# A down product of five matmuls per page, and part sums of the last eight tiles made on TensorE

**Profiler page.** One profiled execution on the slowest core, in us unless ns is written; L12 is line 12 of the kernel. 1 busy time (PEld: TensorE's weight loads), 2 busy tenths in 40 slices (PEclk: granted clock), 3 DMA queues, 4 the chain that ended last, 5 costly groups with the idle time before them and its releaser, 6 DMA issues. The chain is left out here.

```text
span 2578.9 us, 49993 instructions
## 1 busy us (share of the span) xinstructions
PE 2418.3 (94%) x16944; PEld 2246.0 (87%) x16944; DVE 1800.7 (70%) x5081; ACT 1487.7 (58%) x3693; POOL 1137.7 (44%) x1414
## 2 busy tenths in 40 slices
PE   6999999999999999999999999999997899999993
PEld 6999999889898988888898889888987899889993
DVE  5776767776777777777777767767776755666665
ACT  3555555565555555565655555556554666666663
POOL 3333333335353534344444444343534655566443
PEclk9999999999999999999999999999999999999997
DMA  3422303022120202120111121111102755777765
GB/s 99 143 75 83 128 22 133 19 81 67 34 70 28 72 24 81 60 72 30 66 49 59 36 89 65 36 63 33 58 21 96 231 167 159 220 209 216 195 188 155
DMA packets 161781, 240.59 MB, mean 93 GB/s; under 512 B 48240, under 2 KB 122496, under 8 KB 161024
## 3 DMA queue, kind: packets, MB, share of 16 engines
q1 hardware_dynamic: 137184, 178.34, 22.5%
q0 software_dynamic: 24352, 59.05, 7.1%
HBM read 144.74 MB, written 96.07 MB: 93 GB/s over the span
## 5 line engine op out<-in xcount | busy, mean ns | idle before, releaser
L780 POOL TENSOR_SCALAR prob<-prob,rtotal 128x1024 f32<-128x1024 f32 (+7 forms) x512 | 384.8, 752 | 1091.8 <-DVE rtotal L979 1089.6
L1028 DVE TENSOR_TENSOR pTl<-ps_t,pTh 128x512 fp32r<-128x512 f32 (+3 forms) x768 | 410.4, 553 | 142.1 <-ACT pTh L905 139.4
L851 ACT ACTIVATE prob<-ps_s,least 128x1024 f32<-128x1024 f32 (+7 forms) x512 | 378.3, 739 | 144.7 <-DVE least L974 143.7
L905 ACT ACTIVATE pTh<-ps_t 128x512 fp32r<-128x512 f32 (+3 forms) x768 | 348.7, 490 | 79.4 <-PE ps_t L1169 79.2
L974 DVE CUSTOM_DVE_ANT_0 ps_s<-ps_s,mask 128x1024 f32<-128x1024 f32 (+7 forms) x512 | 387.1, 756 | 8.3 <-PE ps_s L1120 8.0
L1169 PE MATMUL ps_t<-ident,prob 128*128 128x128 f32 x2304 | 345.5, 276 | 33.3 <-DVE lg L249 13.8
L1132 PE MATMUL ps_w<-pTh,vh 128*128 128x256 f32 (+1 forms) x1280 | 354.7, 277 | 14.0 <-DVE pTl L1028 10.8
L1132 PE MATMUL ps_w<-pTh,vl 128*128 128x256 f32 (+1 forms) x1280 | 360.2, 281 | 0.0
L1132 PE MATMUL ps_w<-pTl,vh 128*128 128x256 f32 (+1 forms) x1280 | 358.5, 280 | 0.0
L1169 PEld LDWEIGHTS ps_t<-ident,prob 128*128 128x128 f32 x2304 | 261.8, 141 | 70.3 <-POOL prob L780 27.5
L1442 POOL DMA_INDIRECT parts<-acc,tags x224 | 221.5, 989 | 209.9 <-ACT acc L1501 182.9
(11 more groups left out here) (212 smaller groups left out, 6015.3 us busy)
## 6 DMA issues: line engine op xcount, KB each, us to landing
sorted<-in_blank SPq DMA_DIRECT2D x8, 3626.0 KB, 14.2
copies<-res SPq DMA_DIRECT2D x32, 768.0 KB
shared<-parts SPq DMA_DIRECT2D x24, 768.0 KB
shared<-in_wqk SPq DMA_DIRECT2D x64, 256.0 KB, 3.5
xs<-sorted SPq DMA_DIRECT2D x112, 128.0 KB
acc<-sorted SPq DMA_DIRECT2D x112, 128.0 KB
shared<-in_both SPq DMA_DIRECT2D x16, 608.0 KB, 5.1
shared<-in_wv SPq DMA_DIRECT2D x32, 256.0 KB, 3.9
```

Source lines behind the costliest of these rows:

```text
L780: pool.tensor_scalar(e, e, rtotal[:, r % 4:r % 4 + 1], 1.0, ALU.mult, ALU.mult).then_inc(prob_ok, 1)
L851: act.activation(probs(r, nb * n).rearrange("p (b n) -> p b n", b=nb), ps_s[:, r % 2, 0:nb, 0:n], ACT.Exp, bias=least[:, r % 4:r % 4 + 1], ...
L905: act.activation(turned(0, s, 4 * n, nb)[:, :, half * P:(half + 1) * P], src, ACT.Copy).then_inc(tr_hi, 1)
L1028: dve.tensor_tensor(lo, src, hi.bitcast(F32), ALU.subtract).then_inc(tr_lo, 1)
```

**Old kernel.**

| what | value |
|---|---|
| time, median of 3 runs | 2580.25 us (2578.08 to 2583.59) |
| profiled execution: its own time / span | 2580.72 us / 2578.9 us |
| TensorE matmul busy | 2418.3 us (94%) |
| TensorE weight load busy | 2246.0 us (87%) |
| VectorE busy | 1800.7 us (70%) |
| ScalarE busy | 1487.7 us (58%) |
| GpSimd busy | 1137.7 us (44%) |

**Computes.**

```python
x = L0_attn_query                                  # (4, 1024, 256)
x = x + layernorm(attention(layernorm(x)))         # 16 heads of 128, causal
x = x + layernorm(experts(layernorm(x)))

def experts(h):                                    # h: 4096 tokens x 256
    scores = softmax(h @ gate_w.T)                 # 16 experts
    topk_w, topk_idx = top_k(scores, 6)
    for e in range(16):
        out = (silu(h @ w_gate[e].T) * (h @ w_up[e].T)) @ w_down[e].T   # 176 hidden
        y = y + cw[:, e:e+1] * out                 # cw: topk_w where e was chosen, else 0
    return y
```

**Change tried.** The hidden rows are kept 256 columns wide; columns 128 to 175 are copied by GpSimd to columns 192 to 239. The second transpose is then 128 columns wide and waits for that copy, and the second piece of the transposed hidden rows holds the same 48 rows twice. The second piece of the down weights is stored twice as well, its high part in partitions 0 to 63 and its low part in partitions 64 to 127, so that one matmul makes both passes of the high hidden part: five matmuls are left. The split of the weights is shared out anew: GpSimd makes the low part of the first down piece and of the second gate and up piece, VectorE that of the first gate and up piece and of half the partitions of the second down piece. In the last eight tiles VectorE adds parts 3 to 5 to parts 0 to 2 as before; the three sums are then added in PSUM by three matmuls with the identity, and the statistics and the normalization read PSUM.

```diff
@@ -1236,8 +1236,10 @@
         with ExitStack() as over:
             late = [over.enter_context(nc.sbuf_tensor(f"late{j}", [P, 4, TOPK, D], F32)) for j in range(2)]
         wgu = [sb(f"wgu{z}", [P, E, C, F2], F32R) for z in "hl"]
-        wdn = [sb(f"wdn{z}", [P, E, 2, D], F32R) for z in "hl"]
+        wdn = sb("wdn", [P, E, 2, D], F32R)
+        wdn_lo = sb("wdn_lo", [P, E, D], F32R)
         RAW = C * F2 + 2 * D
+        HALF = P // 2
         raw = [shared[:, j * RAW:(j + 1) * RAW] for j in range(3)]
         raw_gu = [shared[:, j * RAW:j * RAW + C * F2].rearrange("p (c f) -> p c f", c=C) for j in range(3)]
         raw_dn = [shared[:, j * RAW + C * F2:(j + 1) * RAW].rearrange("p (c d) -> p c d", c=2) for j in range(3)]
@@ -1249,7 +1251,7 @@
         xs = [xs_low[:, n] for n in range(4)] + [acc[:, n] for n in range(4, 8)]
         tags = sb("tags", [P, 16, ROW - D])
         xT = [sb(f"e_xT{z}", [P, 2, C, P], F32R) for z in "hl"]
-        hid = sb("hid", [P, 2, F])
+        hid = sb("hid", [P, 2, 2 * P])
         hT = [sb(f"hT{z}", [P, 2, 2, P], F32R) for z in "hl"]
         y = acc[:, 0:4]
 
@@ -1348,6 +1355,10 @@
 
             return [(g, t - first) for g, first in enumerate(PAIR) if 12 <= t - first < 24]
 
+        def tail_bank(c):
+
+            return (ps_gu, ps_m)[c // 2 % 2][:, c % 2, 0:D]
+
         def in_use(t, ahead):
 
             return 0 <= t + ahead < pages
@@ -1361,7 +1372,8 @@
             def weight_load(e):
                 if e > 2:
                     sp.wait_ge(gu_lo, e - 2)
-                    sp.wait_ge(dn_lo, e - 2)
+                    sp.wait_ge(dn_last, e - 2)
+                    sp.wait_ge(gu_last, e - 2)
                 sp.dma_start(raw[e % 3], both_d[e]).then_inc(w_in[e % 3], DMA)
 
             def page_load(n):
@@ -1434,7 +1446,13 @@
                 if 0 <= t + 4 < E:
                     e = t + 4
                     pool.wait_ge(dn_hi, e + 1)
-                    pool.tensor_tensor(wdn[1][:, e], raw_dn[e % 3], wdn[0][:, e].bitcast(F32), ALU.subtract).then_inc(dn_lo, 1)
+                    pool.tensor_tensor(wdn_lo[:, e], raw_dn[e % 3][:, 0], wdn[:, e, 0].bitcast(F32), ALU.subtract).then_inc(dn_lo, 1)
+                    pool.wait_ge(gu_hi, e + 1)
+                    pool.tensor_tensor(wgu[1][:, e, 1], raw_gu[e % 3][:, 1], wgu[0][:, e, 1].bitcast(F32), ALU.subtract).then_inc(gu_last, 1)
+                if in_use(t, 1):
+                    n = t + 1
+                    pool.wait_ge(h_ok, n + 2)
+                    pool.tensor_copy(hid[:, n % 2, P + HALF:P + HALF + F - P], hid[:, n % 2, P:F]).then_inc(h_twice, 1)
                 if in_use(t, -1):
                     n = t - 1
                     pool.wait_ge(y_ok, n + 1)
@@ -1489,8 +1507,10 @@
                     act.activation(wgu[0][:, e], raw_gu[e % 3], ACT.Copy).then_inc(gu_hi, 1)
                 if in_use(t, 2):
                     n = t + 2
+                    if n == 0:
+                        act.wait_ge(h_ok, 1)
                     act.wait_ge(gu_ps, n + 1)
-                    act.activation(hid[:, n % 2], ps_gu[:, n % 2, 0:F], ACT.Silu).then_inc(silu_ok, 1)
+                    act.activation(hid[:, n % 2, 0:F], ps_gu[:, n % 2, 0:F], ACT.Silu).then_inc(silu_ok, 1)
                 if in_use(t, -1):
                     n = t - 1
                     act.wait_ge(y_ps, n + 1)
@@ -1519,13 +1539,12 @@
                 act.activation(c_rstd[:], c_var[:], ACT.Exp, scale=-0.5).then_inc(t_ln, 1)
                 act.wait_ge(t_step, 2 * h + 2)
                 for j in range(2):
-                    a = late[h // 2][:, h % 2 * 2 + j, 0]
-                    act.activation(a, a, ACT.Identity, bias=c_bias[:, j:j + 1], scale=c_rstd[:, j:j + 1]).then_inc(t_apply, 1)
+                    act.activation(late[h // 2][:, h % 2 * 2 + j, 0], tail_bank(2 * h + j), ACT.Identity, bias=c_bias[:, j:j + 1], scale=c_rstd[:, j:j + 1]).then_inc(t_apply, 1)
 
         @block.vector
         def _(dve):
             dve.sem_inc(m_out, 2)
-            dve.memset(bank_h[:], 0.0).then_inc(h_ok, 1)
+            dve.memset(hid[:], 0.0).then_inc(h_ok, 1)
             dve.wait_ge(zeroed, 1)
             route.restart(dve, BASE, early)
 
@@ -1602,14 +1621,16 @@
                 if 0 <= t + 4 < E:
                     e = t + 4
                     dve.wait_ge(w_in[e % 3], (e // 3 + 1) * DMA)
-                    dve.tensor_copy(wdn[0][:, e], raw_dn[e % 3]).then_inc(dn_hi, 1)
+                    dve.tensor_copy(wdn[:, e], raw_dn[e % 3]).then_inc(dn_hi, 1)
                     dve.wait_ge(gu_hi, e + 1)
-                    dve.tensor_tensor(wgu[1][:, e], raw_gu[e % 3], wgu[0][:, e].bitcast(F32), ALU.subtract).then_inc(gu_lo, 1)
+                    dve.tensor_tensor(wgu[1][:, e, 0], raw_gu[e % 3][:, 0], wgu[0][:, e, 0].bitcast(F32), ALU.subtract).then_inc(gu_lo, 1)
+                    dve.wait_ge(dn_hi, e + 1)
+                    dve.tensor_tensor(wdn[HALF:, e, 1], raw_dn[e % 3][HALF:, 1], wdn[HALF:, e, 1].bitcast(F32), ALU.subtract).then_inc(dn_last, 1)
                 gap(t, 3)
                 if in_use(t, 2):
                     n = t + 2
                     dve.wait_ge(silu_ok, n + 1)
-                    a = hid[:, n % 2]
+                    a = hid[:, n % 2, 0:F]
                     dve.tensor_tensor(a, ps_gu[:, n % 2, F:F2], a, ALU.mult).then_inc(h_ok, 1)
                 gap(t, 4)
                 for u, o in units_at(t):
@@ -1626,19 +1647,30 @@
                     words = owner[0:1, 1 + first:1 + first + count]
                     dve.tensor_scalar(words, words, 0, E - 1, ALU.max, ALU.min).then_inc(owner_ok, 1)
 
-            def tail_sum(h, j):
-
-                c = 2 * h + j
-                a = late[h // 2][:, h % 2 * 2 + j]
+            def tail_add(c):
+
+                a = late[c // 4][:, c % 4]
                 dve.wait_ge(late_in[c], DMA)
                 half = a[:, 0:3].rearrange("p k d -> p (k d)")
-                dve.tensor_tensor(half, half, a[:, 3:6].rearrange("p k d -> p (k d)"), ALU.add).then_inc(t_sum, 1)
-                dve.wait_ge(t_sum, 4 * c + 1)
-                dve.tensor_tensor(a[:, 0], a[:, 0], a[:, 1], ALU.add).then_inc(t_sum, 1)
-                dve.wait_ge(t_sum, 4 * c + 2)
-                dve.tensor_tensor(a[:, 0], a[:, 0], a[:, 2], ALU.add).then_inc(t_sum, 1)
-                dve.wait_ge(t_sum, 4 * c + 3)
-                dve.bn_stats(c_stats[:, j], a[:, 0]).then_inc(t_sum, 1)
+                dve.tensor_tensor(half, half, a[:, 3:6].rearrange("p k d -> p (k d)"), ALU.add).then_inc(t_add, 1)
+
+            def tail_stats(c):
+
+                dve.wait_ge(t_ps, c + 1)
+                if c > 1:
+                    dve.wait_ge(t_step, c // 2 * 2 - 1)
+                dve.bn_stats(c_stats[:, c % 2], tail_bank(c)).then_inc(t_stat, 1)
+
+            def tail_mean(h):
+
+                dve.wait_ge(t_stat, 2 * h + 2)
+                if h:
+                    dve.wait_ge(t_step, 2 * h)
+                else:
+                    dve.wait_ge(c_apply, 24)
+                for j in range(2):
+                    last = dve.bn_aggr(c_mv[:, j], c_stats[:, j])
+                last.then_inc(t_step, 1)
 
             def tail_shift(h):
 
@@ -1647,17 +1679,16 @@
                     dve.wait_ge(t_apply, 2 * h)
                 dve.scalar_tensor_tensor(out=c_bias[:], in0=c_mv[:, :, 0], scalar=-1.0, in1=c_rstd[:], op0=ALU.mult, op1=ALU.mult).then_inc(t_step, 1)
 
-            for h in range(4):
-                tail_sum(h, 0)
-                if h:
-                    tail_shift(h - 1)
-                tail_sum(h, 1)
-                dve.wait_ge(t_sum, 8 * h + 8)
-                if h == 0:
-                    dve.wait_ge(c_apply, 24)
-                for j in range(2):
-                    last = dve.bn_aggr(c_mv[:, j], c_stats[:, j])
-                last.then_inc(t_step, 1)
+            for c in range(8):
+                tail_add(c)
+                if c:
+                    tail_stats(c - 1)
+                if c > 1 and c % 2 == 0:
+                    tail_mean(c // 2 - 1)
+                if c > 1 and c % 2:
+                    tail_shift(c // 2 - 1)
+            tail_stats(7)
+            tail_mean(3)
             tail_shift(3)
 
         @block.tensor
@@ -1686,10 +1717,9 @@
                     pe.wait_ge(h_ok, t + 2)
                     if t:
                         pe.wait_ge(h_lo, t)
-                    for c in range(2):
-                        rows = min(P, F - c * P)
-                        last = pe.transpose(ps_h[0:rows, c], hid[:, t % 2, c * P:c * P + rows], ident[:])
-                    last.then_inc(h_t, 1)
+                    pe.transpose(ps_h[:, 0], hid[:, t % 2, 0:P], ident[:])
+                    pe.wait_ge(h_twice, t + 1)
+                    pe.transpose(ps_h[:, 1], hid[:, t % 2, P:], ident[:]).then_inc(h_t, 1)
                 if in_use(t, 3):
                     n = t + 3
                     pe.wait_ge(xs_in[n % 8], (n // 8 + 1) * 2 * DMA)
@@ -1705,6 +1735,7 @@
```

(36 more changed lines are left out.)

**After the run.** Run time went up by 3.6%.

The changed kernel takes 2672.78 us (2671.07 to 2674.4, four runs) against 2580.42 us: 92 us slower, ratio 1.0357 with a 95% interval of 1.0339 to 1.0375. The forecast was slower, at 2595 us; the measured time lies far above its range.

A forecast was written before the change was run, and what follows sets the result against it. TensorE was taken to bound the page loop, with GpSimd's copy now in it; -7 (pages without sends) + 35 (sends) - 12 (absorbed) + 3 (weights) - 4 (tail) = +15 us, giving 2595 us, range 2568 to 2616.

The forecast's parts named there:

- One matmul less would free about 19 us on TensorE: Page loop, 224 pages: one down matmul less saves 26 us; the wider second transpose takes some back, leaving about 19 us.
- the 0.03 us per page that the prediction takes off for the wider transpose: Page loop, TensorE: the wider second transpose takes some 0.03 us per page back from the 26 us saved.
- The copy puts GpSimd into TensorE's loop: Page loop: GpSimd's copy for page t+2 stands behind the scatter of page t-1, so TensorE, formerly running ahead, now waits.
- 12 us in slots without a send: Page loop, slots without a send: the copy leaves no slack, so only 7 us of TensorE's 19 us gain is expected.
- 35 us in those with one: Slots with sends: 30 consecutive ones stretch from about 2.2 to 2.8 us, 18 us; 18 in every second slot cost 17 us.
- less 12 us because other stalls would absorb it: Slots with sends: some 12 us of the added cost taken back, because other stalls after the sends are then partly absorbed.
- More GpSimd work with the weights, 3 us: Weight slots: with more work on GpSimd they cost about 3 us.
- The tail, 4 us of gain: Last eight tiles: VectorE loses two additions per tile, 7 us; float32 matmuls and a longer last link leave about 4 us gain.
- The strongest way to the other side: Page loop: GpSimd's lag stays mostly inside existing stalls, TensorE's 19 us and the tail's 4 us show; about 2563 us.

**Why the prediction was right in direction and wrong in size.**

Two causes made the kernel 92 us slower. The larger is the new copy of 48 columns on GpSimd, which TensorE's second transpose waits for: moved to VectorE, with nothing else changed, it gives back 56 us (2672.78 to 2616.61), and 72 us (2641.68 to 2569.64) where the fifth matmul had full rows already. The other is that the fifth matmul takes 64 of the 128 rows: over all rows it gives back 31 us with the copy on GpSimd (2672.78 to 2641.68) and 47 us with the copy on VectorE (2616.61 to 2569.64). With both undone the kernel is 14 us faster than before (2569.64 against 2583.46, ratio 0.995, 0.9933 to 0.9966).

- **One matmul less would free about 19 us on TensorE: wrong.** This is the step that failed outright. It counted matmuls and priced each by the distance of 0.115 us between neighbours, without asking whether the last one, with another number of rows, keeps that distance. It does not: from the fourth down matmul to the next transpose TensorE took 0.52 us where 0.23 is normal, 0.29 us per page, or 65 us if no other wait hid any of it in the 224 pages. The kernel before the change with only its last down matmul cut to 64 rows took 2635.08 us, 52 us more, with the same matmul count; its slots from page 32 to 42, where little else waits, went from 2.11 to 2.44 us. With three adjacent matmuls on 64 rows it took 2632.19 us, so the price is for the change of row count, not for each short matmul. With full rows, and the copy on VectorE, the gain was there: the same slots took 2.00 us against 2.11 before. That is about the whole matmul; the 0.03 us per page that the prediction takes off for the wider transpose show in no run.

The Trainium skill, "TensorE: Matmul & The Clock Gate", Part 3, The mechanism, says that weight loads overlap running matmuls only when their row groups differ, and its section Step-by-step: what each phase is for lets a load go ahead too when it goes to the background weight buffer. The first rule does not hold for the ordinary stream here; the second fits it: loads of 128 rows, on the same rows as the running matmul of 128, started with that matmul, 0.12 us before their own. At a change to 64 rows, which share rows with the 128, the load started 0.21 us behind the start of the running matmul. What holds such a load back no run here shows.

- **The copy puts GpSimd into TensorE's loop: right.** The chain after the change runs eviction, scatter, send, copy, transpose, products, and once round it, which is two slots, takes 5.68 us: 2.84 us per slot, as the prediction had it (2.8). With the copy issued one slot earlier on GpSimd, the same work on every engine, and full rows, the kernel took 2581.22 us instead of 2641.68: the copy's place behind scatter, sends and weight split was most of the cost, not its 0.24 us.
- **Its size: mis-sized, by two terms.** The prediction priced the copy at 12 us in slots without a send, 35 us in those with one, less 12 us because other stalls would absorb it. With full rows, the copy on GpSimd against the copy on VectorE: the stretches with sends (pages 32 to 56, 66 to 86, 100 to 120 and 134 to 152) differ by 12.8 + 11.6 + 10.2 + 8.4 = 43 us, the other pages after page 12 by 12 us. Against the kernel before, these stretches grew by 37 us with full rows, so the 35 us were near. The 12 us taken off were not there: the stalls behind the sends kept their length, as from page 86 to 100, 38.1 us before, 37.9 with the copy on GpSimd, 37.5 with it on VectorE.
- **More GpSimd work with the weights, 3 us: mis-sized.** Pages 0 to 12 took 49.0 us with the copy on GpSimd and 37.5 with it on VectorE, and from the first transpose of inputs to the first eviction of a page it was 18.6 against 14.8 us: 15 us for the copy. The prediction counted the split's longer time, and 37.5 against 33.8 us before is in keeping with that; it missed that the copy stands behind the split, and that the split waits for transfers and for VectorE: TensorE waited 3.58 us for one such copy.
- **The tail, 4 us of gain: about right**, 2.7 us (38.7 to 36.0).

The strongest way to the other side, that GpSimd's lag would hide in stalls the loop has anyway, did not happen: the waits for the copy came on top of those stalls.

**What to carry to other kernels.**

A matmul saved by packing is worth its distance in the stream only if its neighbours keep their number of rows: here one change from 128 to 64 rows and back cost 0.29 us, more than twice the 0.115 us matmul that it saved, while a fifth matmul over all 128 rows kept the normal distance. A tiny operation given to another engine has the price of everything ahead of it in that engine's order: read where in that queue its input becomes ready and where its result is wanted, and issue it there; one slot earlier was worth about 60 us here. Add up such waits in every stage separately, and take nothing off for "absorbed" without a row that shows which stall would end later anyway.

**What the runs showed of the hardware that was not expected.**

The change of row count delays the weight load on both sides (0.21 and 0.31 us between starts instead of 0.12), and among three adjacent matmuls on 64 rows the second still came 0.22 us after the first, and the last keeps the normal 0.12 us. A change in the number of columns does not do this: the transposes of 128 and of 48 columns stood side by side before the change, and the two took 0.22 us together (starts at 2205.48 and, of the transpose behind them, 2205.70 us).

In the weight stretch the kernel that waits for the copy also ran at a lower clock. Busy times and granted clock by windows, first the kernel after, then the one with full rows and the copy on VectorE (columns: window, length, busy us of PE, PEld, DVE, ACT, POOL with counts, PEclk, DMA share, GB/s):

```profile
2000.00:2012.00 12.00, 6.86 (x25) 5.89 (x25) 8.20 (x17) 4.33 (x10) 6.11 (x9) 0.50 0.83 277
```

```profile
2000.00:2012.00 12.00, 8.35 (x42) 6.83 (x40) 10.18 (x24) 6.56 (x16) 6.78 (x8) 0.84 0.82 282
```

In both, TensorE had waited some 5.2 us for a transfer until 1994 or 1995 us. The kernel after then held the lower level (0.50, 1.2 GHz) through these 12 us, with waits such as the 3.58 us above in them; the other had 0.84 in the mean. Over pages 0 to 12, by the same columns, first full rows and the copy on GpSimd, then full rows and the copy on VectorE:

```profile
2016.90:2065.93 49.03, 32.84 (x182) 29.73 (x182) 31.30 (x71) 24.59 (x60) 35.03 (x46) 0.83 0.58 173
```

```profile
2008.81:2046.32 37.51, 29.23 (x182) 25.21 (x183) 36.41 (x87) 25.43 (x61) 34.06 (x34) 0.98 0.83 245
```

With 182 matmuls in each, TensorE was busy 3.6 us longer at the lower clock, of 11.5 us that these pages took longer; the rest is idle time. So the clock looks like the smaller part of the loss with the weights; no run changes it alone.
